# Two of the six weight splits of a routed expert move from VectorE to GpSimd

**Profile.** How to read it: one execution, slowest core, us unless ns; L and a number is a source line. 1 busy time by engine, 2 the same in 40 slices (tenths; PEclk the granted TensorE clock), 3 DMA queues, 4 the chain that set the end, 5 groups by cost and what they waited for, 6 DMA issues and landing times. The chain is left out here.

```text
span 4105.2 us, 54024 instructions
## 1 busy us (share of the span) xinstructions
PE 3990.1 (97%) x17849; PEld 3230.9 (79%) x17852; DVE 1987.8 (48%) x2749; ACT 1913.8 (47%) x2451; POOL 764.2 (19%) x925
## 2 busy tenths in 40 slices
PE   7999999999989999999999999799999999999998
PEld 6888888888767888888888888577777777777776
DVE  4232323232346555555555555565556555655564
ACT  3222222222246667667667666543444344443442
POOL 2010111101013100000000000133333333333332
PEclk9999999999989999999999999999999999999999
DMA  4112121211121000100000100564656566665562
GB/s 163 65 78 77 74 79 72 82 69 74 41 83 42 32 31 31 61 31 31 31 31 31 61 31 10 180 224 170 218 175 223 177 214 228 212 224 202 194 220 87
DMA packets 197684, 446.83 MB, mean 109 GB/s; under 512 B 19705, under 2 KB 36281, under 8 KB 193794
## 3 DMA queue, kind: packets, MB, share of 16 engines
q1 hardware_dynamic: 165170, 346.24, 23.7%
q0 software_dynamic: 32464, 99.94, 7.1%
HBM read 345.38 MB, written 104.68 MB: 110 GB/s over the span
## 5 line engine op out<-in xcount | busy, mean ns | idle before, releaser
L85 PE MATMUL gate<-xT,w_hi 128*128 128x512 f32 x1536 | 602.3, 392 | 2.6 <-DVE b2all L961 2.6
L87 PE MATMUL gate<-xT,w_lo 128*128 128x512 f32 x1536 | 601.4, 392 | 0.0
L86 PE MATMUL gate<-xT,w_hi 128*128 128x512 f32 x1536 | 599.3, 390 | 0.0
L1200 DVE TENSOR_TENSOR wlo<-raw,whi 128x2048 fp32r<-128x2048 f32 x192 | 435.9, 2283 | 12.6 <-ACT whi L1196 12.6
L1404 PE MATMUL tY<-whi,thT 128*128 128x512 f32 x1264 | 430.2, 411 | 8.4 <-DVE thT L1334 8.3
L521 DVE TENSOR_TENSOR h_act<-h_act,psU 128x512 f32<-128x512 f32 x128 | 87.9, 687 | 686.1 <-PE psU L87 686.0
L1196 ACT ACTIVATE whi<-raw 128x2048 fp32r<-128x2048 f32 x192 | 367.6, 1915 | 45.7 <-PE tU L87 23.3
L85 PEld LDWEIGHTS gate<-xT,w_hi 128*128 128x128 f32 x1536 | 289.3, 188 | 64.8 <-DVE b2all L961 4.2
L86 PEld LDWEIGHTS gate<-xT,w_hi 128*128 128x128 f32 x1536 | 289.6, 189 | 62.0
L87 PEld LDWEIGHTS gate<-xT,w_lo 128*128 128x128 f32 x1536 | 289.2, 188 | 62.5
L995 DVE SCALAR_TENSOR_TENSOR log_f<-gate,b1s,log_f 128x512 f32<-128x512 f32 x128 | 96.1, 751 | 420.6 <-ACT log_f L902 420.6
(11 more groups left out here) (193 smaller groups left out, 8412.9 us busy)
## 6 DMA issues: line engine op xcount, KB each, us to landing
raw<-in_L_ffn_routed_gate_w SPq DMA_DIRECT2D x64, 1024.0 KB, 6.4
raw<-in_L_ffn_routed_up_w SPq DMA_DIRECT2D x64, 1024.0 KB, 5.4
raw<-in_L_ffn_routed_down_w SPq DMA_DIRECT2D x64, 1024.0 KB, 5.5
xT_dram<-xT SPq DMA_DIRECT2D x16, 2048.0 KB, 6.3
xT<-xT_dram SPq DMA_DIRECT2D x14, 2048.0 KB, 8.0
x_in<-in_L_attn_x SPq DMA_DIRECT2D x16, 1024.0 KB, 5.8
xs_dram<-x_in SPq DMA_DIRECT2D x16, 1024.0 KB, 4.4
ss_dram<-y_sb SPq DMA_DIRECT2D x64, 256.0 KB, 2.1
```

The source lines that it names most:

```text
L85: pe.matmul(out, w[0], x[0], start=start, stop=False)
L86: pe.matmul(out, w[0], x[1], start=False, stop=False)
L87: return pe.matmul(out, w[1], x[0], start=False, stop=stop)
L1200: eng.tensor_tensor(wlo[q][:], raw[q][:], whi[q][:], ALU.subtract).then_inc(wlo_done[q], 1)
```

**Old kernel.**

| what | value |
|---|---|
| time, median of 3 runs | 4105.99 us (4104.12 to 4106.93) |
| time of the profiled execution | 4106.93 us, its span 4105.2 us |
| TensorE (PE) busy | 3990.1 us, 97% of the span |
| VectorE (DVE) busy | 1987.8 us, 48% |
| ScalarE (ACT) busy | 1913.8 us, 47% |
| GpSimd (POOL) busy | 764.2 us, 19% |
| mean granted TensorE clock | 0.992 of full speed |
| routed stage, 2620 to 4090 us: PE busy | 1435.34 of 1470.00 us |
| the same stage: DVE, ACT, POOL busy | 840.08, 619.90, 514.33 us |

**Computes.**

```python
def reference(x, W1, b1, W2, b2, init_h, gate_w, sgw, suw, sdw, rgw, ruw, rdw):
    xn = _layernorm(x, axis=-1)
    s = _L0_attn_ref(xn, W1, b1, W2, b2, init_h)      # recurrence over the sequence
    g = _silu(_L0_ffn_ref(xn, gate_w, sgw, suw, sdw, rgw, ruw, rdw))
    return x + s * g

def _L0_ffn_ref(...):                                 # E = 32 experts, I = 1024
    shared_out = _swiglu(x, shared_gate_w, shared_up_w, shared_down_w)
    logits = x @ gate_w
    topk_ids = jnp.argmax(logits, axis=-1)
    scores = jax.nn.sigmoid(jnp.max(logits, axis=-1))[:, None]
    xs = x * scores
    tokens_per_expert = jnp.zeros((E,), jnp.int32).at[topk_ids].add(1)
    order = jnp.argsort(topk_ids)
    sorted_x = xs[order]
    g = _grouped_mm(sorted_x, routed_gate_w, tokens_per_expert)
    u = _grouped_mm(sorted_x, routed_up_w, tokens_per_expert)
    d = _grouped_mm(jax.nn.silu(g) * u, routed_down_w, tokens_per_expert)
    return shared_out + d[jnp.argsort(order)]
```

**Change tried.** GpSimd computes `wlo` of the parts U0 and D0, in place of VectorE. For the first expert it splits U0 before its first tile and D0 at the end of the first tile's body. In a tile that is the last of its expert it splits both at the end of its body, after the gathers of that tile have been issued. VectorE keeps the other four parts, in their order. The operation and the semaphores are the same.

```diff
     G0, U0, G1, U1, D0, D1 = range(PARTS)
+    BY_POOL = (U0, D0)
...
             fetch(xg[:], xs_dram, at_next[:], xg_loaded)
+            split_lo(pool, U0, 0)
 
             def body(t, e, switch):
...
                 fetch(ss[:], ss_dram, at_this[:], ss_loaded)
                 fetch(xr[:], x_rows, at_this[:], xr_loaded)
+                if isinstance(t, int):
+                    split_lo(pool, D0, 0)
+                if switch:
+                    split_lo(pool, U0, e + 1)
+                    split_lo(pool, D0, e + 1)
...
         def _(dve):
             def lo(q, e):
-                split_lo(dve, q, e)
+                if q not in BY_POOL:
+                    split_lo(dve, q, e)
...
             lo(G0, 0)
             x_lo(0)
-            lo(U0, 0)
             lo(G1, 0)
...
                 if isinstance(t, int):
-                    lo(D0, 0)
                     lo(D1, 0)
                 h_mul(1)
-                nxt(U0)
                 nxt(G1)
...
-                nxt(D0)
                 dve.wait_ge(zs_done, t + 1)
```

**Effect.** Slower: a run takes 3.1% more time than it did.

The changed kernel takes 4233.6 us (median of 4 runs, 4230.7 to 4236.3) against 4106.5 us before (4 runs): ratio 1.031, 95% interval 1.029 to 1.033, or 127 us more. Its profiled execution took 4225.3 us, with a span of 4223.6 us; it is some 8 us shorter than the timed ones, so the trace accounts for 118 of the 127 us.

What follows compares the result with a forecast made beforehand. TensorE was taken to bound the routed stage, its few waits being for VectorE. A switching tile's terms made th 2.4 us late, say 2.6 us x 31 = 81 us, giving 4187 us; range 4120 to 4235 us.

Steps and rivals of the forecast that it cites:

- main mechanism: Tiles that switch experts: GpSimd's splits hold up VectorE's splits (both read pairs of SBUF inputs), so TensorE waits; 81 us in all.
- GpSimd's second split: At an expert switch: D0's split on GpSimd goes next after VectorE's G1 split (2.28 us), and U1's waits again.
- GpSimd's price: One weight split on GpSimd: 4.4 us, the geometric middle between bounds of 2.28 and 8.4 us.
- the 90 us that it names: Loss over the switches if a GpSimd split takes the skill's 4497 ns, by the prediction's own sum.
- The sum of a tile: Switching tile: from GpSimd free at 3009.3, splits and VectorE's work end with th at 3028.0 against 3025.6, 2.4 us late.
- the same 0.2 us on top: Per switch: 2.4 us late raised to 2.6 us for some back-to-back switches and later GpSimd gathers.
- No slack at TensorE's tH behind a switch: VectorE's last split ends at 3025.04, straight before the th that tH needs, so TensorE waits for any delay.
- GpSimd's gathers later: GpSimd's gathers come later, one of two reasons for taking 2.6 us a switch in place of 2.4 us.
- The way to the other side: If GpSimd's reads don't hold VectorE: 4.6 us lighter per switch, 12.5 us of TensorE waits vanish, 4093 us; faster: chance 0.18.

**Why the prediction was right in its main mechanism, and short in its size.**

Its direction and its main mechanism held, and the time fell at the upper edge of its range. The lower clock was missing from the sum, GpSimd's second split was held by another engine than the prediction said, and the sum has a slip.

- Main cause of the 127 us, shown: when GpSimd splits two of the six weight parts, VectorE's own splits stand still until GpSimd's end, and TensorE then waits for what VectorE brings next: th, the product of gate and up that TensorE transposes into tH, and thT, the low part of that transpose. VectorE's mean split went from 2.28 to 3.81 us, TensorE's wait for th from 1.4 to 72.9 us. With GpSimd writing the same blocks for longer, but reading nothing, VectorE's split was back at 2.29 us and the waits for th and thT were gone. The prediction drew this from one 0.18 us copy of GpSimd's that had taken 1.99 us beside a split, and expected it the other way round as well. The Trainium skill, "SBUF — State Buffer", section "Who interferes with whom", says that a VectorE instruction with two SBUF inputs contends with a GpSimd instruction that reads SBUF, not with one that only writes it, and calls the shared ports an exclusive lock. The traces agree: every stretched split ended 2.15 to 2.16 us after one of GpSimd's (a split alone takes 2.28 us), and beside GpSimd's 1.81 us writes none was stretched.
- GpSimd's price: it was put at 4.4 us between bounds of 2.28 and 8.4 us, and measured 4.64 us. The Trainium skill, "GPSIMD Engine Reference", section 3.1, gives 4.50 us for an operation of this size; the trace shows 3% more. Put into the prediction's sum, that price would give 102 us as an estimate, and not the 90 us that it names.
- The sum of a tile: its terms give 19.23 us, so th would end at 3028.5 us and not at 3028.0, 2.9 us late and not 2.4; with the same 0.2 us on top that is 96 us and 4202 us, not 81 and 4187. It also says that VectorE does four splits in a tile that switches experts; before the change it did six, which touches no term. From the start of U0's split on GpSimd to TensorE's tH the changed kernel took 19.6 us at 23 of 31 switches and 20.8 us at the other 8, where the kernel before has 16.55 us in the tile that was summed: about 3 us late in most.
- GpSimd's second split: the prediction let D0's start behind VectorE's G1 split, 2.28 us after U0's end. In the trace ScalarE's rounding of D0 releases it, 1.9 us after U0's end at 26 switches and 3.2 us at 5; these 5 are the ones with the longest waits for th (3.3 to 3.4 us). That the stretch from U0's start to the end of VectorE's U1 split came out at 13.36 us both in the sum and in the tile at 3037 us is luck: each of GpSimd's splits took 0.2 us more than forecast, and what lay between and behind them 0.5 us less in all.
- No slack at TensorE's tH behind a switch: right. The prediction had th 2.4 us late, about 2.6 us a switch with side effects, 81 us in all; TensorE's waits for th and thT rose by 71.5 and 18.9 us, 90.4 us over 31 switches or 2.9 us each.
- Missing: the clock. The sum ended with the waits, but after such a wait TensorE may run at 1.2 GHz. Behind the stage's first stretch it did so for 54.6 us against 3.4 us, and its busy time rose by 27.4 us, 24.7 of them by the clock. That makes up more than half of the gap between the 81 us forecast and the 127 us measured, and most of it against the 96 us that the terms give.
- "GpSimd's gathers later", a small share of the 0.2 us a switch that the prediction added: in the changed kernel nothing shows, as TensorE waits 4.7 us for xg, the gathered rows of a tile, the same as before. The cost seems hidden behind the wait for th: with GpSimd writing only, so that nothing collides, it came out at 56.4 us, and that kernel, at 4141.8 us, was still slower than the one before (4105.8 us).
- The way to the other side, 4093 us if GpSimd did not hold VectorE, was wrong both ways. With no collision but GpSimd as busy it was 4142 us. With the two splits gone from both engines it was 4064 us; that gain of 41 us is more than the 12.5 us of waits named for VectorE, as 14.2 us of idle time before tG put down to "issue" went too, and 17.3 us of busy time.
- The two parts: U0 alone on GpSimd costs 19.5 us (4125.3 us), D0 alone 135.9 us (4241.7 us), and both together 127 us. D0's split stretches VectorE's U1 split, behind which zb, yo, the D1 split and th stand in line; U0's stretches G1's, with only thT close behind. Why D0 alone spends twice as long at 1.2 GHz as both together wasn't settled: its waits for th are mostly 2.7 to 2.9 us long, those of both together mostly 2.1 to 2.2 us, which may be the reason, but no run changed the length of a wait by itself.

**What to carry to other kernels.**

Before moving elementwise work from VectorE to GpSimd, look for VectorE operations with both inputs in SBUF at the same time: here each one that met a GpSimd split waited for its end, and freeing VectorE of 4.6 us a switch cost it 6.3 us (194 us over 31). Ask also what the new work waits for (here ScalarE's rounding) and what stands behind it in GpSimd's own queue: with the collision gone, a gather that was hidden before became the next wait. And add to each new wait of TensorE what its clock may lose behind it.

**What the runs showed of the hardware that was not expected.**

- GpSimd's queued work can go ahead of a VectorE operation that already waits. With a split in four pieces of 1.29 us, 56 of 63 stretched VectorE splits waited for two or three ends of pieces, and the kernel was slower (4266.6 us) than with whole splits (4233.6 us).
- By the traces, VectorE's splits also hold up the issue of GpSimd's gathers and scatters, though no run tried this by itself. In the changed kernel 61 of 313 such issues after 2640 us took 2.1 to 3.0 us, where the others took 0.94 to 1.02 us; each of the 61 met a VectorE split and ended 0.82 to 0.90 us after it.
- The clock followed the length of the waits only loosely. Of two waits for th of 3.39 and 3.36 us in the changed kernel, the matmuls behind the first kept a pitch of 0.23 us, those behind the second had 0.43 us for a while.
